# Layer 1 of a pair-attention kernel: transposes of the softmax output in four groups of two heads

## The edit

TensorE transposes the heads in four groups, (0, 1), (2, 3), (4, 5), (6, 7), where before it did single heads and pairs in an order of its own. The two banks become one PSUM tensor of two banks, and each head of a group has its own. A group begins when both its heads are divided and all heads of earlier groups are evicted, and one signal follows its eight transposes. Maxima, exponentials, reciprocals, divisions and evictions go by head number, and their places in the lists of the engines are new. The bias of layer 1 is stored with the head as its first index.

```diff
--- before.py
+++ after.py
@@ -376,7 +375,7 @@
             loop_ends_peeled(engine, TILES // (2 * PAIR_BUFS), body)
 
         late_pairs = range(TILES // 2, TILES)
-        late_raw = raw + [m.bias1[:, a].rearrange("p h k -> p (h k)").rearrange("p (q e z) -> p q e z", e=2, z=P) for a in range(KC)]
+        late_raw = raw + [m.bias1[:, a * NH1 // KC:(a + 1) * NH1 // KC].rearrange("p h a k -> p (h a k)").rearrange("p (q e z) -> p q e z", e=2, z=P) for a in range(KC)]
         late_loaded = pair_loaded + [sem(f"late_loaded{a}") for a in range(KC)]
 
         def late_place(tile):
@@ -589,7 +588,7 @@
         def _(act):
             for h in range(NH1):
                 act.wait_ge(bias_mm, h + 1)
-                nc.scalar.activation(m.bias1[:, :, h], b_bias[h % 6][:].rearrange("p (a c) -> p a c", a=KC), ACT.Copy).then_inc(bias_out, 1)
+                nc.scalar.activation(m.bias1[:, h], b_bias[h % 6][:].rearrange("p (a c) -> p a c", a=KC), ACT.Copy).then_inc(bias_out, 1)
             statistics.scalar(act, 0)
 
         @block.tensor
@@ -598,7 +597,7 @@
                 wait(pe, bias_out, h - 5)
                 for kc in range(KC):
                     for qc in range(KC):
-                        last = nc.tensor.transpose(b_bias[h % 6][:, kc * W + qc * P:kc * W + (qc + 1) * P], m.bias1[:, qc, h, kc * P:(kc + 1) * P], m.ident[:])
+                        last = nc.tensor.transpose(b_bias[h % 6][:, kc * W + qc * P:kc * W + (qc + 1) * P], m.bias1[:, h, qc, kc * P:(kc + 1) * P], m.ident[:])
                 last.then_inc(bias_mm, 1)
             statistics.tensor(pe, 0)
             statistics.tensor(pe, 1)
@@ -700,7 +699,7 @@
             for p in range(2, BUFS):
                 load_image(p, p)
             for a in range(KC):
-                sp.dma_start(m.bias1[:, a], pair_bias.rearrange("g (j u h) (a k) -> (g j u) h a k", h=NH1, u=4, a=KC)[:, :, a]).then_inc(bias1_loaded, 16)
+                sp.dma_start(m.bias1[:, :, a], pair_bias.rearrange("g (j u h) (a k) -> (g j u) h a k", h=NH1, u=4, a=KC)[:, :, a]).then_inc(bias1_loaded, 16)
             for p in range(2, BUFS):
                 load_weights(p, p)
 
@@ -1297,12 +1296,7 @@
     UNROLL, BUFS = 4, 4
     AHEAD = 5
     QUADS = NH1 // 4
-    TURNS = (1, 2, 3, 0, 5, 4, 7, 6)
-    EXPS = (1, 2, 3, 0, 6, 5, 7, 4)
-    MAXIMA = (1, 2, 3, 0, 6, 7, 5, 4)
-    INVERSES = (1, 0, 2, 3, 6, 7, 5, 4)
-    DIVISIONS = (1, 2, 0, 3, 5, 4, 6, 7)
-    BIASED = (1, 2, 3, 0, 5, 4, 6, 7)
+    DUOS = NH1 // 2
     with ExitStack() as ctx:
         sem = lambda name: ctx.enter_context(nc.semaphore(f"l1_{name}"))
         sems = lambda name, n: [sem(f"{name}{i}") for i in range(n)]
@@ -1325,7 +1319,7 @@
         inv = sb("inv", [P, NH1, KC])
         by_channel = sb("by_channel", [P, 3, HC])
         b_xqv, b_kgo = m.psum[0], m.psum[1]
-        b_s, b_t = m.psum[2:6], m.psum[6:8]
+        b_s = m.psum[2:6]
         loaded = sems("loaded", BUFS)
         y_loaded, y_stored = sems("y_loaded", BUFS), sems("y_stored", BUFS)
         stat_mm, stat_ready, x_mm, x_whole, x_high, x_ready = (sem(n) for n in (
@@ -1339,9 +1333,9 @@
             "max_ready", "exp_ready", "inv_ready", "p_ready", "t_mm", "t_ready"))
         block = ctx.enter_context(nc.Block())
 
-        def count(s, h, order):
-
-            return NH1 * s + order.index(h) + 1
+        def count(s, h):
+
+            return NH1 * s + h + 1
 
         def rows(engine, row):
             over_rows(engine, C0, UNROLL, row, ahead=AHEAD, behind=1, ends=2)
@@ -1468,9 +1462,9 @@
                 pe.wait_ge(k_ready, s + 1)
                 for j in range(4):
                     if quad:
-                        pe.wait_ge(exp_ready, count(s, j, EXPS))
+                        pe.wait_ge(exp_ready, count(s, j))
                     else:
-                        wait(pe, exp_ready, count(s - 1, 4 + j, EXPS))
+                        wait(pe, exp_ready, count(s - 1, 4 + j))
                 for c in range(KC):
                     for a, b in ((0, 0), (0, 1), (1, 0)):
                         for j in range(4):
@@ -1479,16 +1473,16 @@
                                                     kk_[b][channels, k % 2, quad], start=a + b == 0, stop=a == 1, tile_position=(D1 * j, 0))
                 last.then_inc(s_mm[quad], 1)
 
-            def transposes(t, k, h):
-                s = UNROLL * t + k
-                pe.wait_ge(p_ready, count(s, h, DIVISIONS))
-                same = [g for g in TURNS if g % 2 == h % 2]
-                ahead = same[same.index(h) - 1]
-                wait(pe, t_ready, count(s if same.index(h) else s - 1, ahead, BIASED))
-                for kc in range(KC):
-                    for qc in range(KC):
-                        last = nc.tensor.transpose(b_t[h % 2][:, kc * W + qc * P:kc * W + (qc + 1) * P],
-                                                   probs[:, h, qc, kc * P:(kc + 1) * P], m.ident[:])
+            def transposes(t, k, duo):
+
+                s = UNROLL * t + k
+                pe.wait_ge(p_ready, count(s, 2 * duo + 1))
+                wait(pe, t_ready, NH1 * s + 2 * duo)
+                for h in (2 * duo, 2 * duo + 1):
+                    for kc in range(KC):
+                        for qc in range(KC):
+                            at = kc * W + qc * P
+                            last = nc.tensor.transpose(m.turned[:, h % 2, at:at + P], probs[:, h, qc, kc * P:(kc + 1) * P], m.ident[:])
                 last.then_inc(t_mm, 1)
 
             def attend(t, k):
@@ -1538,42 +1532,37 @@
                 if has(2):
                     keys(t, k + 2)
                 if has(0):
-                    transposes(t, k, 5)
-                    transposes(t, k, 4)
+                    transposes(t, k, 2)
                 if has(1):
                     scores(t, k + 1, 1)
                 if has(5):
                     turn(t, k + 5)
                 if has(0):
-                    transposes(t, k, 7)
-                    transposes(t, k, 6)
+                    transposes(t, k, 3)
                 if has(-1):
                     project_out(t, k - 1)
                 if has(2):
                     values(t, k + 2)
-                if has(1):
-                    transposes(t, k + 1, 1)
                 if has(0):
                     attend(t, k)
                 if has(2):
                     scores(t, k + 2, 0)
                 if has(1):
-                    transposes(t, k + 1, 2)
+                    transposes(t, k + 1, 0)
                 if has(2):
                     gates(t, k + 2)
                 if has(3):
                     queries(t, k + 3)
                 if has(1):
-                    transposes(t, k + 1, 3)
-                    transposes(t, k + 1, 0)
+                    transposes(t, k + 1, 1)
             rows(pe, row)
 
         @block.scalar
         def _(act):
             def exponents(t, k, h):
                 s = UNROLL * t + k
-                act.wait_ge(max_ready, count(s, h, MAXIMA))
-                wait(act, t_mm, count(s - 1, h, TURNS))
+                act.wait_ge(max_ready, count(s, h))
+                wait(act, t_mm, DUOS * (s - 1) + h // 2 + 1)
                 for c in range(KC):
                     last = nc.scalar.activation(probs[:, h, c], b_s[h % 4][:, c * W:(c + 1) * W], ACT.Exp, bias=neg_max[:, h, c:c + 1],
                                                 accum_out=total[:, h, c:c + 1])
@@ -1638,23 +1627,23 @@
                 if has(5):
                     group_norm(t, k + 5)
                 if has(1):
+                    exponents(t, k + 1, 4)
+                    exponents(t, k + 1, 5)
                     exponents(t, k + 1, 6)
-                    exponents(t, k + 1, 5)
                     exponents(t, k + 1, 7)
-                    exponents(t, k + 1, 4)
                 if has(2):
                     values_out(t, k + 2)
                 if has(0):
                     output_high(t, k)
                 if has(2):
+                    exponents(t, k + 2, 0)
                     exponents(t, k + 2, 1)
-                    exponents(t, k + 2, 2)
                     gates_out(t, k + 2)
                 if has(3):
                     queries_out(t, k + 3)
                 if has(2):
+                    exponents(t, k + 2, 2)
                     exponents(t, k + 2, 3)
-                    exponents(t, k + 2, 0)
                 if has(4):
                     x_high_part(t, k + 4)
                 if has(3):
@@ -1667,22 +1656,23 @@
             def maxima(t, k, h):
                 s = UNROLL * t + k
                 dve.wait_ge(s_mm[h // 4], s + 1)
-                wait(dve, exp_ready, count(s - 1, h, EXPS))
+                wait(dve, exp_ready, count(s - 1, h))
                 nc.vector.tensor_reduce(neg_max[:, h], b_s[h % 4][:].rearrange("p (a c) -> p a c", a=KC), AX.X, ALU.max, negate=True).then_inc(max_ready, 1)
 
             def inverse(t, k, h):
                 s = UNROLL * t + k
```

(127 more changed lines are left out.)

## The computation

```python
def _L1_conv_ref(msa_repr, pair_repr, gate_proj, qkv_proj, out_proj, bias_proj):
    bias = jnp.einsum('nijz,zh->nhij', pair_repr, bias_proj)[:, None]
    gate = jax.nn.sigmoid(msa_repr @ gate_proj).reshape(bs, s, r, head, c)
    q, k, v = jnp.split(msa_repr @ qkv_proj, 3, axis=-1)
    ...
    sim = jnp.einsum('nsqhc,nskhc->nshqk', q, k) * scale
    sim = jax.nn.softmax(sim, axis=-1)
    sim = sim + bias
    attend = jnp.einsum('nshqk,nskhc->nsqhc', sim, v) * gate
    out = attend.reshape(bs, s, r, cm) @ out_proj
    return out
...
x = x + _L0_conv_ref(_gn(x), ...)
x = x + _L1_conv_ref(_gn(x), ...)
```

## Baseline

| | |
|---|---|
| time, median of 3 | 4741.86 us (4741.61 to 4747.02) |
| profiled execution, span | 4747.5 us |
| PE busy | 4524.4 us (95%) |
| DVE busy | 3871.7 us (82%) |
| ACT busy | 3721.7 us (78%) |
| POOL busy | 3618.2 us (76%) |

### Profiler output for the unedited kernel

One profiled execution on the slowest core, in us unless ns is written; L12 is line 12 of the kernel. 1 busy time (PEld: TensorE's weight loads), 2 busy tenths in 40 slices (PEclk: granted clock), 3 DMA queues, 4 the chain that ended last, 5 costly groups with the idle time before them and its releaser, 6 DMA issues. The chain is left out here.

```text
span 4747.5 us, 149476 instructions
## 1 busy us (share of the span) xinstructions
PE 4524.4 (95%) x43063; PEld 3667.4 (77%) x43063; DVE 3871.7 (82%) x12844; ACT 3721.7 (78%) x11384; POOL 3618.2 (76%) x6054
## 2 busy tenths in 40 slices
PE   5567999999999999999999979999999999999999
PEld 1124777777777777777777768899888888988887
DVE  4443888889888998899888968888888888888887
ACT  2235888888888888888888868888888888888886
POOL 3443888888888888888888837777777777777776
PEclk8778999999999999999999989999999999999999
DMA  9996111111111111111111111111111111111111
GB/s 353 354 352 206 55 63 53 62 60 55 62 53 62 60 56 62 53 62 60 56 62 53 56 41 55 53 49 51 53 53 53 53 53 52 49 52 53 53 53 35
DMA packets 237486, 383.53 MB, mean 81 GB/s; under 512 B 18804, under 2 KB 156664, under 8 KB 225016
## 3 DMA queue, kind: packets, MB, share of 16 engines
q1 hardware_dynamic: 237304, 381.64, 23.7%
HBM read 309.22 MB, written 72.35 MB: 80 GB/s over the span
## 5 line engine op out<-in xcount | busy, mean ns | idle before, releaser
L1780 POOL TENSOR_SCALAR l_probs<-l_probs,l_inv 128x256 f32<-128x256 f32 x2048 | 941.8, 479 | 376.6 <-DVE l_inv L1677 376.6
L732 POOL TENSOR_SCALAR l_probs<-l_probs,l_inv 128x256 f32<-128x256 f32 x2048 | 936.8, 475 | 115.0 <-DVE l_inv L1159 114.7
L1059 ACT ACTIVATE l_probs<-l_probs,l_neg_max 128x256 f32<-128x256 f32 x2048 | 1014.5, 499 | 0.7 <-DVE l_neg_max L1151 0.3
L1578 ACT ACTIVATE l_probs<-bank,l_neg_max 128x256 f32<-128x256 f32 x2048 | 942.4, 476 | 46.2 <-DVE l_neg_max L1671 39.4
L1684 DVE TENSOR_TENSOR l_probs_t<-bank,bias 128x512 f32<-128x512 f32 x1024 | 669.7, 685 | 129.8 <-PE bank L1490 114.9
L1151 DVE CUSTOM_DVE_ANT_0 l_probs<-bank,bias 128x256 f32<-128x256 f32 x2048 | 743.1, 419 | 5.5 <-PE bank L897 4.0
L1671 DVE TENSOR_REDUCE l_neg_max<-bank 128x2 f32<-128x512 f32 x1024 | 674.6, 682 | 44.3 <-PE bank L1478 35.5
L950 PE MATMUL bank<-ident,l_probs 128*128 128x128 f32 x4096 | 615.8, 278 | 0.3 <-ACT l_probs_t L1098 0.3
L950 PEld LDWEIGHTS bank<-ident,l_probs 128*128 128x128 f32 x4096 | 468.0, 141 | 136.0 <-issue 50.0
L1490 PE MATMUL bank<-ident,l_probs 128*128 128x128 f32 x4096 | 561.1, 275 | 4.6 <-POOL l_probs L1780 3.2
L988 PE MATMUL bank<-l_probs_t,l_v 128*64 128x256 f32 x4096 | 498.5, 385 | 0.7 <-ACT l_probs_t L1098 0.7
(11 more groups left out here) (207 smaller groups left out, 13605.6 us busy)
## 6 DMA issues: line engine op xcount, KB each, us to landing
fp_x<-in_x_dram SPq DMA_DIRECT2D x32, 1024.0 KB, 6.1
fp_ln_w<-in_L_conv_ln_w_dram SPq DMA_DIRECT2D x32, 1024.0 KB, 8.1
fp_ln_b<-in_L_conv_ln_b_dram SPq DMA_DIRECT2D x32, 1024.0 KB, 10.6
l_x<-in_x_dram SPq DMA_DIRECT2D x128, 256.0 KB, 2.9
l_ln_w<-in_L_conv_ln_w_dram SPq DMA_DIRECT2D x128, 256.0 KB, 3.2
l_ln_b<-in_L_conv_ln_b_dram SPq DMA_DIRECT2D x128, 256.0 KB, 3.4
x<-l_y SPq DMA_DIRECT2D x128, 256.0 KB, 2.0
l_x<-x SPq DMA_DIRECT2D x128, 256.0 KB, 2.9
```

Source lines behind the costliest of these rows:

```text
L732: last = nc.gpsimd.tensor_scalar(probs[:, r, h, c], probs[:, r, h, c], inv[:, r, h, c:c + 1], 1.0, ALU.mult, ALU.mult)
L1059: last = nc.scalar.activation(probs[:, r, h, c], probs[:, r, h, c], ACT.Exp, bias=neg_max[:, r, h, c:c + 1], scale=-1.0, accum_out=total[: ...
L1578: last = nc.scalar.activation(probs[:, h, c], b_s[h % 4][:, c * W:(c + 1) * W], ACT.Exp, bias=neg_max[:, h, c:c + 1], accum_out=total[:, h ...
L1780: last = nc.gpsimd.tensor_scalar(probs[:, h, c], probs[:, h, c], inv[:, h, c:c + 1], 1.0, ALU.mult, ALU.mult)
```

## Forecast, written ahead of the run

TensorE was taken to set the pace, with VectorE's list now tied more tightly to it: 1.0 + 1.3 - 0.15 = 2.15 us a row, over some 126 rows 271 us, giving 5012 us, between 4880 and 5075.

## Timing with the edit

Change in run time: +11.8%.

| | before | after |
|---|---|---|
| time, median | 4741.86 us (4741.61 to 4747.02) | 5302.66 us (5302.5 to 5305.57) |
| span of the profiled execution | 4747.5 us | 5300.8 us |
| PE busy | 4524.4 us (95%) | 4729.7 us (89%) |
| mean granted clock, 3200 to 3700 us | 1.00 | 0.94 |

The changed kernel takes 1.118 times the time of the one before (95% interval 1.1164 to 1.1196), 561 us more. Layer 0 is as before: in 2000 us of it TensorE gets through 16448 matmuls after and 16466 before. Layer 1 begins with its first normalization at 2784.4 us before and 2778.3 after, so all of the difference lies in layer 1.

What follows compares the result with a forecast made beforehand.

Steps and rivals of the forecast that it cites:

- two waits of TensorE for VectorE: Layer 1: transposes of heads 2 and 3 wait about 1.0 us for evictions, attention times values about 1.3 us for the residual.
- 1.0 us before the transposes that follow the keys: Heads 2 and 3: their eviction stands behind the queries' low part and two reciprocals, so the next transposes wait about 1.0 us.
- 1.3 us before attention: Attention times values waits about 1.3 us for the residual, placed behind both evictions, four maxima and two reciprocals.
- the 7.5 of the prediction: From start of transposes to attention: 1.2 for a pair's results, two evictions of 1.29, five passes of 0.68, 0.31; 7.5 us.
- The gap of 0.17 us before attention: TensorE's existing gap before attention in each row, which may vanish; entered in the sum as minus 0.15 us.

## Looking back

### Why the prediction was wrong

The prediction forecast the right direction, slower, but 5012 us (4880 to 5075) instead of 5302.66, and it named the wrong cause: two waits of TensorE for VectorE, 2.15 us a row.

**The main cause is where GpSimd's new order puts the low part of the normalized input (the subtraction in `x_low_part`): behind the low part of the keys and two heads of divisions.** That closes a loop: ScalarE's copy of the keys, then four of GpSimd's jobs (low keys, two divisions, low input), then ScalarE's next normalization, then TensorE's values and its list behind them up to the transposes that follow the queries, then ScalarE's list up to its next copy of the keys. The changed kernel's waits show ScalarE idle 4.6 us a row for that low part and TensorE idle 2.3 us a row before its values. With this one job moved ahead, the changed kernel took 4915.08 us, 388 of the 561 us less. The old kernel with only the same job moved behind took 5627.96 us instead of 4744.11.

**The failing step was the list of waits.** The prediction looked for the new limit on VectorE alone, "how tightly VectorE's list is tied to TensorE's", and summed two waits there. It followed neither the order of GpSimd nor what ScalarE's first job of each row waits for: one of two buffers of the normalized input (l_xf), freed by GpSimd's subtraction. Rows of the kernel before show how little there was to spare:

```profile
3513.50 0.64 ACT L1588 ACTIVATE l_xn_high<-l_xf 128x512 fp32r<-128x512 f32 x1
...
3514.22 1.29 POOL L1764 TENSOR_TENSOR l_xn_low<-l_xf,l_xn_high 128x512 fp32r<-128x512 f32 x1 [0.22 <-ACT l_xn_high L1588]
...
3515.87 1.02 ACT L1613 ACTIVATE l_xf<-bank,l_by_channel 128x256 f32<-128x256 f32 x2 [0.75 <-PE bank L1401]
```

The normalization waited 0.75 us for TensorE's transposes and not for GpSimd, whose subtraction had ended at 3515.51, 0.36 us ahead. It had started 0.08 us after the high part was there; in the changed kernel it starts 4.17 us after (3508.28 to 3512.45). The low keys in front of it wait for ScalarE's copy of the keys until 1.11 us after the high part is there, and they and the two divisions take the other 3.06 us. That is far more than the 0.36 us to spare.

**The waits that the prediction did name exist, but stand in parallel with the larger one.** With only VectorE's order altered (the residual ahead of the last two maxima, the evictions of heads 2 and 3 ahead of the low part of the queries) the kernel took 5301.5 us, and the values' wait grew from 2.3 to 2.8 us. They count only once the loop is gone. The changed kernel with the low input moved ahead is still 171 us slower than the kernel before, and its two waits, 1.28 us a row over 127 rows, are about 163 of these; so "slower" would have held for the predicted reason too, at 171 us and not 271. Altering VectorE's order then moved 4915.08 to 4828.16 us, 87 us.

**Their size was off as well.** The prediction said 1.0 us before the transposes that follow the keys and 1.3 us before attention; with the low input moved ahead TensorE waited 0.70 and 0.58. It had added whole durations of VectorE's instructions, 0.68 us each. Back to back they start closer together than they last, as the changed kernel's timeline shows:

```profile
3510.05 0.68 DVE L1660 TENSOR_REDUCE l_neg_max<-bank 128x2 f32<-128x512 f32 x1
3510.65 0.22 DVE L1666 RECIPROCAL l_inv<-l_total 128x2 f32<-128x2 f32 x2
3510.78 0.67 DVE L1660 TENSOR_REDUCE l_neg_max<-bank 128x2 f32<-128x512 f32 x1
3511.38 1.29 DVE L1674 TENSOR_TENSOR l_probs_t<-bank,bias 128x512 f32<-128x512 f32 x2
3512.59 1.28 DVE L1660 TENSOR_REDUCE l_neg_max<-bank 128x2 f32<-128x512 f32 x2
```

A maximum of 0.68 us lets the next instruction start after 0.60, two reciprocals take 0.13, and two evictions of 1.29 take 1.21. From the start of a pair's transposes to attention the chain took 6.9 us (3617.06 to 3623.93 with the low input moved ahead), not the 7.5 of the prediction. The Trainium skill says in Perfetto Trace Analysis, section Per-instruction lifecycle, that a VectorE row of the profile runs until the write is acknowledged, while the next instruction may begin to prefetch when execution has finished; these rows agree in that pitch and duration differ, by 0.08 us.

**A term was left out: TensorE's clock.** In the changed kernel the granted clock fell to 0.50, that is 1.2 GHz, in two rows of three, after the 2.3 us in which the values waited, and such rows took 19.95 us instead of 18.3. Over 127 rows that is 2/3 x 1.65 x 127, about 140 us; the other 3.2 us a row of the loop (18.3 against 15.1) make about 406. Together they are 546 of the 561 us lost. The split is an estimate, read from rows of one trace and not from a run that held the clock up.

**What held.** The number of matmuls is 43063 in both kernels, a single eviction takes 680 ns after and 685 before, so the bias by head and the two-bank tensor did not change what an eviction takes. The gap of 0.17 us before attention, which the prediction took off its sum, is gone in the kernel with both GpSimd's and VectorE's order altered, but nothing is won by it: TensorE's scores behind attention wait 0.61 instead of 0.41 us.

The rival that a group of two heads with one signal is what costs is bounded by the changed kernel with both GpSimd's and VectorE's order altered: 4828.16 us, 1.018 times the time before. There the grouping and all that is left of the change cost 84 us together, against 561.

### What to carry to other kernels

When the job lists of several engines are reordered together, go through every engine's list and follow each buffer that is freed late, also on engines that are idle a third of the time. A low-priority job that frees a buffer for the first job of another engine's list belongs as early as its input allows. Waits on separate paths into the same pipeline do not add up: the longest loop counts, and mending the others only makes its wait longer (2.3 to 2.8 us here). For a chain on one engine, sum the distances between starts (0.60 us for a maximum of 0.68), not the durations.

### What the runs showed of the hardware

The granted clock of TensorE fell after waits inside a row. In the changed kernel it went from 1.00 to 0.50 in the second microsecond or so after a wait of 2.3 us, and back to 1.00 some 3 us later, and it did so in two rows of three. The next row, with a wait of 2.24 us, had no drop; these rows do not show why. With the low input moved ahead, where the longest single wait is 0.70 us, it stayed at 1.00 from 3200 to 3700 us, although TensorE was still not busy for 28 of those 500 us. The Trainium skill, TensorE: Matmul & The Clock Gate, Part 1, lists two states of the gate, 1.2 and 2.4 GHz. The trace agrees: but for those in which it changes, the single microseconds of the changed kernel stand at 0.50 or at 1.00, and the mean of 0.94 over the stretch is a mix of the two.
